# First cross attention: a projection's seven tiles spread over four periods of each half in place of five

## The chip, the cores and the metric

One core of one Trainium2 chip runs the whole program. The metric is the device time of one execution in microseconds (us). The engines are named by their jobs: TensorE (PE in the profile, PEld for its weight loads) multiplies and transposes, VectorE (DVE) and ScalarE (ACT) do element-wise work, GpSimd (POOL) splits numbers here, and SyncE (SP) issues the transfers (DMAs). Each engine takes its own instructions in the order of the program and waits on semaphores for the others.

## What the reference computes

Six layers work on 128 rows `x` of 256 values; the change touches the first alone, a cross attention with 16 heads of 16 values against 12,544 rows of context:

```
q = split_heads(layernorm(x) @ Wq + bq)
k = split_heads(ctx @ Wk + bk);  v = split_heads(ctx @ Wv + bv)
scores = where(mask == 0, -1e12, q @ k.T / sqrt(16))
x = x + merge_heads(softmax(scores) @ v) @ Wo + bo
```

After it come a local attention, a feed-forward layer with routed experts, a second cross attention (16 heads of 64 values, the same context), a linear attention and a second routed layer.

## The kernel before

The context is worked in 14 **blocks** of 896 rows (7 tiles of 128). A block has 16 **periods**, one for each head; `Cross.period` (line 105) writes down which groups of work a period holds, and every engine's program is made from that one list, so the order is the same on all of them. The softmax is online: a running maximum and rescaled sums.

In period h TensorE first issues the scores of head h (`scores`, line 1312), then the period's groups, and in four periods of a block a weighted sum (`weighted`, line 1336), which is probabilities times values for four heads: heads 0 to 3 in period 7, 4 to 7 in period 10, 8 to 11 in period 15, and 12 to 15 in period 2 of the next block. VectorE copies an odd key group, takes the masked maximum of head h (line 855), and then does its share of the groups. ScalarE first takes the exponential of head h - 1 (line 701), and only then does its share of the groups of period h (`period`, line 705).

The groups are these. A **natural** group projects one tile of 128 context rows to keys and values for eight heads (`project_keys`, line 1274): seven matmuls into a bank of a ring of three PSUM banks, a leading copy by ScalarE (rounded to 16 bits, line 663) and a trailing copy by VectorE (the rest, line 823), which sets the bank free. Seven naturals make one **half**: periods 2 to 6 project the second eight heads of the same block, periods 10 to 14 the first eight heads of the next block. A **keys** group turns the finished naturals for two heads (`turn_keys`, line 1288); it is copied out by ScalarE (line 677) when its number is even and by VectorE (line 840) when it is odd. The first keys group of each half, in periods 7 and 15, waits until all seven naturals of its half have had their trailing copies. A **probs** group transposes a head's probabilities, a **context** group the next context rows, a **factors** group the factors of rescaling (period 2 and 10, with VectorE's updates of `den` on lines 872 and 879).

A group claims the bank that the group three places before it in the list has set free (`claim`, line 1249; `banks`, line 52). What of a period stands in which order is decided by these lines:

```python
        if h % 8 != 2:
            return keys + nat[0:1] + turned[0:1] + nat[1:2] + turned[1:2] + ([] if last else self.context_at(h))
        factors = [("factors", h // 8 - 1)] if not (kind == "first" and h == 2) else []
        return keys + turned + factors + nat
```

Of ten heads (`sent`: 0 to 4 and 8 to 12) the probabilities are not turned by TensorE. GpSimd splits them into a leading and a trailing part (`halves`, line 608: a cast on line 618, a difference on line 620), once the exponential of that head is done, one head after the other; then SP issues a transposing transfer for each (line 474), and the weighted sum waits for its landing (line 1348). The second cross attention is made of the same class `Cross` with no sent heads; its key turns go by transfers.

Of the kernel before, what the change touches and what calls it, by code (L numbers as in the profile page):

```python
# [29 lines left out]
class Cross:  # L30
# [63 lines left out]

    def natural_at(self, h):

        tiles = {2: (0,), 3: (1, 2), 4: (3,), 5: (4, 5), 6: (6,)}
        return (1 if h < HEADS // 2 else 0), tiles.get(h % (HEADS // 2), ())

    def context_at(self, h):  # L100
# [1555 lines left out]
```

## Time and profile before

| | us |
|---|---|
| median of 3 runs | 1909.38 |
| lowest and highest of them | 1905.83 and 1915.31 |
| profiled execution, its own time | 1913.85 |
| its span, first to last instruction | 1912.1 |

The rows further down are of that profiled execution; times in them are us from the start of its span, and the start of a row is followed by its duration. A bracket tells how long the engine stood idle before the row and what ended that. The first cross attention's blocks lie between 44.8 and 654 us; the block shown is the seventh, and its period 0 begins with VectorE's maximum at 309.09.

### The profile page before, as it was taken

To read this page: it belongs to the slowest core of one execution; us is meant where nothing else is said; L and a number is where in the kernel's file an instruction comes from. 1 tells how busy PE (TensorE), PEld (TensorE's weight loads), DVE (VectorE), ACT (ScalarE), POOL (GpSimd) and SP (SyncE) were. 2 spreads that over 40 slices of the span, in tenths; PEclk is the share of its full clock that TensorE was granted. 3 is DMA by queue.
4 is the path that set the end of the run, shared out by engine and by line. 5 is a ranking of instruction groups with operands and counts; after the bars stand their busy time and mean duration, and the time that the engine had idled before them with its cause. 6 is when DMAs were issued, how large, how long until landed. Compare 5 with 4: busy or idle time off the path is not lost.

```text
span 1912.1 us, 48723 instructions
## 1 busy us (share of the span) xinstructions
PE 1632.2 (85%) x17765; PEld 1136.6 (59%) x17765; DVE 1387.3 (73%) x2857; ACT 1154.2 (60%) x2365; POOL 442.4 (23%) x353
## 2 busy tenths in 40 slices
PE   4888888888888647966999999999999999985798
PEld 2555555555555436843666666666666666664688
DVE  4888888998889743044888888888888888884100
ACT  2777777777777611213767677677677676771222
POOL 2777766777766500000000000000000000000000
PEclk9999999999999766977999999999999999996799
DMA  5565555565554423703433433333334333230376
GB/s 165 129 141 137 134 134 125 138 143 135 139 136 106 98 88 151 242 0 75 81 84 72 77 74 80 86 71 73 80 74 91 71 69 80 55 106 22 129 268 222
DMA packets 508954, 209.34 MB, mean 109 GB/s; under 512 B 465418, under 2 KB 496612, under 8 KB 508644
## 3 DMA queue, kind: packets, MB, share of 16 engines
q1 hardware_dynamic: 508900, 208.61, 43.9%
q8 instruction: 35, 0.57, 0.1%
q14 instruction: 19, 0.16, 0.0%
HBM read 92.83 MB, written 0.13 MB: 49 GB/s over the span
## 4 chain that ended last, share of the span: by engine, by line
PE 52%; DVE 17%; issue 16%; DMA 8%; ACT 4%; POOL 2%; DVEq 1%; SPq 1%; ACTq 0%; POOLq 0%
PE ps_ring L1282 9%; PE ps_s L1332 8%; PE ps_o L1362 8%; PE ps_o L1282 5%; PE ps_s L1239 4%; PE ps_ring L1233 4%; DVE probsT L823 3%; PE ps_o L1233 3%; DMA wout<-in_L_ffn_W_dram 3%; PE ps_o L1465 3%; DMA win<-vals 2%; DVE blkmax L858 2%; DVE vals L823 2%; DVE den L872 2%; PE ps_ring L1270 1%
## 5 line engine op out<-in xcount | busy, mean ns | idle before, releaser
L1282 PE MATMUL ps_ring<-w,ctxT 128*128 128x256 f16 (+1 forms) x1512 | 290.5, 329 | 2.2 <-DVE vals L823 1.4
L858 DVE TENSOR_REDUCE blkmax<-ps_s 128x1 f32<-128x896 f32 x224 | 243.3, 1086 | 38.9 <-PE ps_s L1332 34.4
L823 DVE SCALAR_TENSOR_TENSOR probsT<-ps_ring,probsT 128x384 f16<-128x384 f32 (+1 forms) x406 | 241.6, 609 | 23.3 <-ACT probsT L663 23.2
L855 DVE CUSTOM_DVE_ANT_0 masked_s<-ps_s,mask_add,negprev 128x896 f32<-128x896 f32 x224 | 256.6, 1146 | 0.0
L663 ACT ACTIVATE probsT<-ps_ring 128x384 f16<-128x384 f32 (+1 forms) x406 | 210.8, 537 | 46.7 <-PE ps_ring L1233 45.7
L701 ACT ACTIVATE probs<-ps_s,negcur 128x896 f32<-128x896 f32 x224 | 226.8, 1013 | 8.4 <-DVE negcur L860 8.3
L663 ACT ACTIVATE vals<-ps_ring 128x256 f16<-128x256 f32 (+1 forms) x252 | 121.4, 487 | 158.8 <-PE ps_ring L1282 119.5
L1362 PE MATMUL ps_o<-probsT,vals 128*64 128x128 f16 (+1 forms) x7840 | 208.2, 221 | 9.2 <-DMA probsT<-win 6.3
L1362 PEld LDWEIGHTS ps_o<-probsT,vals 128*64 128x64 f16 (+1 forms) x7840 | 180.7, 105 | 39.0 <-issue 39.0
L1282 PEld LDWEIGHTS ps_ring<-w,ctxT 128*128 128x128 f16 x1512 | 141.6, 98 | 99.0 <-DVE vals L823 2.1
L823 DVE SCALAR_TENSOR_TENSOR vals<-ps_ring,vals 128x256 f16<-128x256 f32 (+1 forms) x252 | 137.5, 554 | 58.3 <-ACT vals L663 54.4
L1282 PE MATMUL ps_o<-w,ctxT 128*128 128x256 f16 (+1 forms) x840 | 162.5, 330 | 7.8 <-DVE vals L823 5.1
L1233 PE MATMUL ps_ring<-ident,probs 128*128 128x128 f32 x1050 | 162.7, 275 | 2.6 <-ACT probs L701 1.8
L1233 PEld LDWEIGHTS ps_ring<-ident,probs 128*128 128x128 f32 x1050 | 127.0, 141 | 31.2 <-DVE vals L823 7.0
L823 DVE SCALAR_TENSOR_TENSOR probsT<-ps_o,probsT 128x512 f16<-128x512 f32 (+1 forms) x210 | 132.6, 631 | 17.3 <-ACT probsT L663 17.3
L663 ACT ACTIVATE probsT<-ps_o 128x512 f16<-128x512 f32 (+1 forms) x210 | 116.8, 556 | 37.4 <-PE ps_o L1233 37.4
L1012 DVE SCALAR_TENSOR_TENSOR X<-ps_o,comb,X 128x256 f32<-128x256 f32 x24 | 11.6, 484 | 171.8 <-PE ps_o L1465 171.8
L701 ACT ACTIVATE probs<-masked_s,negcur 128x896 f32<-128x896 f32 x112 | 116.9, 1044 | 29.9 <-DVE negcur L855 29.8
L1332 PE MATMUL ps_s<-kT,q 128*128 128x512 f16 x448 | 125.1, 362 | 7.3 <-DVE negcur L855 4.6
L701 ACT ACTIVATE wout<-masked_s,negcur 128x896 f32<-128x896 f32 x112 | 116.5, 1040 | 23.2 <-DVE negcur L855 22.4
L1332 PE MATMUL ps_s<-win,q 128*128 128x512 f16 x448 | 105.7, 360 | 18.6 <-DMA win<-vals 17.6
L663 ACT ACTIVATE vals<-ps_o 128x256 f16<-128x256 f32 (+1 forms) x140 | 68.3, 488 | 87.1 <-PE ps_o L1282 62.9
(317 smaller groups left out, 2811.8 us busy)
## 6 DMA issues: line engine op xcount, KB each, us to landing
ctx_nat<-in_ctx_dram SPq DMA_DIRECT2D x28, 896.0 KB, 4.6
win<-in_L_ffn_W_dram SPq DMA_DIRECT2D x16, 1024.0 KB, 4.9
wout<-in_L_ffn_W_dram SPq DMA_DIRECT2D x16, 1024.0 KB, 7.2
win<-in_L_ffn_W_in_dram SPq DMA_DIRECT2D x8, 1024.0 KB, 5.0
wout<-in_L_ffn_W_out_dram SPq DMA_DIRECT2D x8, 1024.0 KB, 7.3
mask_raw<-in_mask_Bx1xSxS_ik_dram SPq DMA_DIRECT2D x14, 448.0 KB, 3.4
vals<-in_L_xattn_Wkv_dram SPq DMA_DIRECT2D x1, 2048.0 KB, 11.2
probsT<-win SPq DMA_TRANSPOSE x112, 3.5
```

Source lines behind the costliest of these rows:

```text
L663: act.activation(dst, src, ACT.Copy, scale=scale).then_inc(L.high, 1)
L701: act.activation(whole(L, k), src, ACT.Exp, bias=negcur[:, k:k + 1], scale=-1.0 if L.masked else 1.0, accum_out=rowsum[:, k:k + 1]).then_i ...
L823: dve.scalar_tensor_tensor(out=dst, in0=src, scalar=scale, in1=lead, op0=ALU.mult, op1=ALU.subtract).then_inc(L.ring_free[bank], 1)
L855: dve.tensor_tensor_reduce(masked_s[:, n, :], s, mask_add[:, :], 1.0, negprev[:, h:h + 1], ALU.add, ALU.min, negcur[:, h:h + 1]).then_inc( ...
L858: dve.tensor_reduce(blkmax[:, h:h + 1], s, AX.X, ALU.max).then_inc(L.blkmax, 1)
L872: dve.tensor_tensor(den[:, heads], den[:, heads], by_row(L)[:, heads, 0], ALU.mult)\
L1233: ins = pe.transpose(dst[:, t * P:(t + 1) * P], src[:, t * P:(t + 1) * P], ident[:, :])
L1239: ins = pe.matmul(dst, lhs(c), rhs(c), start=c == 0, stop=c == chunks - 1)
L1282: ins = pe.matmul(dst, ctxT[:, x, c, t * P:(t + 1) * P], w16[:, c, y, half * w:(half + 1) * w], start=i == 0, stop=i == len(passes) - 1 an ...
L1332: ins = pe.matmul(ps_s[:, 1024 * n + t0 * P:1024 * n + t1 * P], q16[:, h, i, :], k[:, t0 * P:t1 * P], start=i == 0, stop=i == passes - 1)
L1362: ins = pe.matmul(ps_o[k * L.width:(k + 1) * L.width, start:start + P], stationary(L, t, head, v), probsT[:, head % L.slots, p, t * P:(t + ...
L1465: ins = pe.matmul(ps_o[:, (j % 2) * 512:(j % 2) * 512 + D], hT[:, j % 2, m, :], wout[:, j, m, :], start=m == 0, stop=m == HT - 1)
```

## The change

```diff
     def natural_at(self, h):
-        tiles = {2: (0,), 3: (1, 2), 4: (3,), 5: (4, 5), 6: (6,)}
+        tiles = {2: (0, 1), 3: (2, 3), 4: (4, 5), 5: (6,)} if self.sent else {2: (0,), 3: (1, 2), 4: (3,), 5: (4, 5), 6: (6,)}
         return (1 if h < HEADS // 2 else 0), tiles.get(h % (HEADS // 2), ())
```

In the first cross attention (the one with sent heads) a half's seven naturals stand 2, 2, 2 and 1 in periods 2 to 5 instead of 1, 2, 1, 2 and 1 in periods 2 to 6. No instruction is added or taken away. In the list, natural 3 and the keys group of period 4 (or 12) change places, and with that their banks; all other groups keep their place among the groups, while the scores, maxima and exponentials stand at other points between them. The second cross attention keeps its list.

## Rows read from the trace of the kernel before

**Rows 1.** Busy time by engine in one block of the loop (windows view).

```profile
309.10:353.25 44.15, 37.46 (x536) 24.46 (x535) 39.41 (x96) 34.58 (x70) 31.18 (x22) 1.00 0.56 135
```

**Rows 2.** Timeline of VectorE in that block: maxima of period 0, here and next; key copy.

```profile
309.09 1.15 DVE L855 CUSTOM_DVE_ANT_0 masked_s<-ps_s,mask_add,negprev 128x896 f32<-128x896 f32 x1
...
352.70 0.62 DVE L840 COPY kT<-ps_ring 128x896 f16<-128x896 f16 x1 [0.84 <-PE ps_ring L1306]
353.25 1.15 DVE L855 CUSTOM_DVE_ANT_0 masked_s<-ps_s,mask_add,negprev 128x896 f32<-128x896 f32 x1
```

**Rows 3.** Timeline of TensorE: weighted sums of periods 7 and 15.

```profile
328.99 0.97 PE L1362 MATMUL ps_o<-probsT,vals 128*32 128x128 f16 x56
...
350.34 0.96 PE L1362 MATMUL ps_o<-probsT,vals 128*32 128x128 f16 x56 [0.20 <-DMA probsT<-win]
```

**Rows 4.** Waits over the 14 blocks (44.8 to 654 us): total us, times, longest.

```profile
DVE probsT L823 <- ACT probsT L663: 32.6, 27, 1.3
...
POOL win L618 <- ACT wout L701: 9.6, 13, 0.7
...
PE ps_o L1362 <- DMA probsT<-win: 3.9, 13, 0.9
```

**Rows 5.** Timeline of SP: transpose of head 11.

```profile
346.68 1.48 SPq L474 DMA_TRANSPOSE probsT<-win  x1
```

**Rows 6.** Line L474 in the block: the transposes' time from issue to landing.

```profile
DMA to landing us min/median/max: 3.4/3.4/4.4
```

**Rows 7.** Timeline of GpSimd in the block: halves of heads 1, 10 and 11.

```profile
315.60 1.89 POOL L620 TENSOR_TENSOR win<-probs,win 128x896 f16<-128x896 f32 x1
...
340.76 0.93 POOL L618 CAST win<-wout 128x896 f16<-128x896 f32 x1 [0.74 <-ACT wout L701]
...
344.62 1.89 POOL L620 TENSOR_TENSOR win<-wout,win 128x896 f16<-128x896 f32 x1
```

**Rows 8.** Timeline of ScalarE, periods 10 and 11: leading copy of a tile, exponential of head 10.

```profile
339.19 0.38 ACT L663 ACTIVATE vals<-ps_o 128x256 f16<-128x256 f32 x1 [1.26 <-PE ps_o L1285]
339.48 1.03 ACT L701 ACTIVATE wout<-masked_s,negcur 128x896 f32<-128x896 f32 x1
```

**Rows 9.** Timeline of VectorE, periods 5 to 7.

```profile
323.09 0.08 DVE L855 DVE_READ_ACCUMULATOR2_ANT negcur<- 128x1 f32 x1
323.32 0.76 DVE L823 SCALAR_TENSOR_TENSOR vals<-ps_ring,vals 128x256 f16<-128x256 f32 x2
324.00 1.15 DVE L855 CUSTOM_DVE_ANT_0 masked_s<-ps_s,mask_add,negprev 128x896 f32<-128x896 f32 x1
...
325.07 0.42 DVE L823 SCALAR_TENSOR_TENSOR vals<-ps_o,vals 128x256 f16<-128x256 f32 x1
...
327.76 0.69 DVE L823 SCALAR_TENSOR_TENSOR probsT<-ps_ring,probsT 128x512 f16<-128x512 f32 x1 [1.20 <-ACT probsT L663]
```

**Rows 10.** Timeline of ScalarE, periods 7 and 15: exponential, key copy, leading copy, mask.

```profile
325.26 1.04 ACT L701 ACTIVATE wout<-masked_s,negcur 128x896 f32<-128x896 f32 x1 [0.41 <-DVE negcur L855]
...
326.33 0.92 ACT L677 ACTIVATE kT<-ps_ring 128x896 f16<-128x896 f16 x1
327.14 0.59 ACT L663 ACTIVATE probsT<-ps_ring 128x512 f16<-128x512 f32 x1
...
350.93 1.85 ACT L685 ACTIVATE mask_add<-mask_raw 128x896 f32<-128x896 f32 x1
```

**Rows 11.** Timeline of TensorE, period 7: first transpose of the key turn.

```profile
325.54 0.23 PE L1299 MATMUL ps_ring<-ident,vals 128*128 128x128 f16 x1 [1.24 <-DVE vals L823]
```

**Rows 12.** Timeline of TensorE, periods 2 and 3: two tiles of the projection back to back.

```profile
315.99 0.82 PE L1282 MATMUL ps_o<-w,ctxT 128*128 128x256 f16 x6
...
316.89 0.83 PE L1282 MATMUL ps_ring<-w,ctxT 128*128 128x256 f16 x6
```

**Rows 13.** Timeline of VectorE: den update of period 2, den update of period 10.

```profile
315.80 1.72 DVE L879 TENSOR_TENSOR den<-den,rowsum 128x8 f32<-128x8 f32 x1
...
340.31 0.15 DVE L879 TENSOR_TENSOR den<-den,rowsum 128x8 f32<-128x8 f32 x1
```

## The prediction

> **What bounds the kernel now.** I name the exponential of head h exp h, VectorE's maximum max h, the natural groups n0 to n6. The windows view comes first: in a block of 44.15 us VectorE is busy for 39.4, TensorE for 37.5, ScalarE for 34.6, GpSimd for 31.2, and TensorE's granted clock is 1.00, the upper of its two levels [rows 1]. No engine is full, so the block's length is set by a chain that changes engines: from max 0 to the next block's max 0 are 353.25 - 309.09 = 44.16 us [rows 2]. The waits over the whole loop show how evenly the blocks repeat: one that is 0.74 long in this block stands there 13 times with 9.6 us in all [rows 4], so what a block gains or loses counts 12 to 14 times.
>
> The chain is read backwards from the block's end. VectorE stands idle for 0.84 us before the key copy that opens the next block, released by TensorE's key turn [rows 2]. That turn stands behind the scores of head 0 and the weighted sum of heads 8 to 11 (period 15). This sum begins at 350.34, after 0.20 us of idleness that a transfer ended [rows 3]; over the loop a weighted sum waits 13 times for a transfer [rows 4]. The transfer is head 11's: issued at 346.68 [rows 5], landed 3.4 later [rows 6], at 350.1. It was issued as soon as GpSimd had split head 11 (344.62 + 1.89 = 346.51), and GpSimd works without a pause from head 10 on, which it begins at 340.76 after idling 0.74 us for exp 10 [rows 7]; that is the wait with the 13 equal places [rows 4]. And exp 10 begins at 339.48, not when its maximum is there, but behind the leading copy of n0, for which ScalarE idled 1.26 us [rows 8]. So in the second half of a block **exp 10, two splits, a transfer, the weighted sum and the key turn** set the start of the next block, with no slack.
>
> In the first half there are two waits on the path. VectorE idles 1.20 us in period 7 for ScalarE's leading copy of head 5 [rows 9], once in each of 27 halves [rows 4]. That copy follows ScalarE's key copy, and this follows exp 6 [rows 10]. TensorE's key turn, in front of the key copy, waited 1.24 us for n6's trailing copy [rows 11].
>
> **The change part by part.** Nothing is issued more or less often, no DMA is moved, and neither SP's nor GpSimd's list changes; what changes is what stands in front of what.
>
> *Second half: n1 moves ahead of exp 10.* ScalarE does exp 10 at the head of period 11. Before, one leading copy (n0) stood in period 10; now two do, and the second can start only when TensorE has finished n1. TensorE now does n1 right after n0, and two naturals back to back begin 316.89 - 315.99 = 0.90 us apart [rows 12]. So n1's leading copy starts at 339.19 + 0.90 = 340.09, and exp 10, which begins 0.29 after the copy in front of it [rows 8], at 340.38 in place of 339.48: **0.90 us later**. Behind it wait GpSimd's head 10 (its 0.74 of idleness becomes 1.64), head 11 in the same train, SP's transfer, the weighted sum and VectorE's key copy. No link has room. Exp 11, for which head 11's split could wait as well, needs max 11 alone and is over before GpSimd is through with head 10. The weighted sum already starts 0.2 late. So the whole 0.90 reaches the next block. Its bounds are 0.70 (if TensorE would have needed its idle 0.20 anyway) and 0.91. The last block projects nothing in its second half, so there are 13: 13 x 0.90 = 11.7 us.
>
> *First half: the same move delays exp 2* by 0.9, and with it GpSimd's heads 2 and 3 by at most that. The weighted sum of period 7 covers it: from head 10's split to head 11's landing were 350.1 - 340.76 = 9.3 us, so head 3, whose train passes head 2 at 315.60 + 1.89 = 317.49 [rows 7], lands at about 326.8, and its weighted sum begins at 328.99 with no wait [rows 3]. Of these 2.2 us, 1.3 are left; were they gone, each further 0.1 would cost 14 x 0.1.
>
> *First half: n6 moves ahead of max 6.* VectorE does n6's trailing copy before max 6 instead of after it. One such copy takes (324.00 - 323.32) / 2 = 0.34 us. Against it, VectorE no longer waits for n4 and n5, whose leading copies now come a period earlier: the hole between 323.09 and 323.32 closes (0.23) [rows 9]. Max 6 ends 0.1 us later, and so do exp 6, the key copy and head 5's leading copy [rows 10], for which VectorE waits anyway: +0.1 us. The key turn on TensorE now comes over 1 us earlier, but the key copy stands behind exp 6 on ScalarE, which ends at 325.26 + 1.04 = 326.30 and has the copy right behind it at 326.33 [rows 10]. So the earlier turn buys 0.03 at most. Bounds: +0.34 (the hole does not close) and -0.21 (VectorE's own list ends that much earlier, and ScalarE follows). I take +0.1 in 13 blocks (the opening block is set by another chain): 1.3 us.
>
> *The opening of a block.* In the second half, too, one trailing copy moves ahead, so ScalarE comes out of period 15 some 0.34 us later, where VectorE is 0.9 later; I estimate that exp 0, and GpSimd's first split behind it, come up to 0.1 us earlier against VectorE than now. VectorE's second update of `den` takes 1.72 us there and ends when GpSimd's difference does, at 315.60 + 1.89 = 317.49 [rows 7, 13], so it ends up to 0.1 earlier too: -0.1 in 12 blocks, -1.2 us; bounds 0 and -0.2. Here a rule of the Trainium skill bears (SBUF — State Buffer, "Who interferes with whom"): a VectorE instruction with two SBUF inputs contends with a GpSimd instruction that reads SBUF, and the one issued second waits until the first is done. The trace agrees: the same update takes 0.15 us where GpSimd is idle [rows 13].
>
> *Sum:* 11.7 + 1.3 - 1.2 = 11.8, say 12 us. The profiled execution's own 1913.85 us (span 1912.1) would become 1926. It stands 4.5 us above the median, 1909.38, which would become **1921.4**. With all bounds at one end the sum runs from 13 x 0.70 - 13 x 0.21 - 12 x 0.2 = 4.0 to 13 x (0.91 + 0.34) = 16.3 us.
>
> **The rivals.** *The late transfer is hidden after all (no change).* Were some other work to cover the weighted sum of period 15, VectorE's next limit would be ScalarE's mask copy, which ends at 350.93 + 1.85 = 352.78 [rows 10], 0.47 before max 0. With that copy some 0.35 later there is about 0.1 to gain in a half, which the first half's 0.1 takes back: 1909.4. For it: the wait was only 0.20. Against it: GpSimd idles for exp 10 in all 13 blocks [rows 4]. Chance 0.20.
>
> *The key turn decides (faster).* If the key copies of periods 7 and 15 followed TensorE's turn rather than the exponential, 1.1 us of the turn's wait would come back in each of 14 first halves: 1909.4 - 15.4 = 1894. It decides from the point where the exponential ends clearly before the turn; turn and exponential now end together, within 0.03 us, which speaks for it a little, but exp 6 itself does not become earlier. Chance 0.06.
>
> *GpSimd and VectorE fall in another step.* Should the order of GpSimd and VectorE at the `den` update tip over, one update of 1.72 would cost 0.15 [rows 13], 1.57 less in 12 blocks: 1921.4 - 18.8 = 1902.6. It decides from a shift of over 1.5 us between the two, and I expect 0.1. Chance 0.03. (This is the rule of the Trainium skill's page named above, taken the other way.)
>
> *More than forecast.* The hole in period 5 stays, and the block's opening gives nothing back: 16.3 us, 1925.7. Chance 0.03.
>
> *The change does nothing,* since the new deal holds only where there are sent heads; the first cross attention has ten, so this is no more than 0.01, at 1909.4.
>
> **How the numbers follow.** The forecast keeps 0.67. About 0.5% (9.5 us) is what a measurement of this kernel can tell from no change; the forecast is 2.5 us beyond that, and its own spread, with that of three runs (1905.8 to 1915.3), leaves about one time in seven short of it. Slower: 0.86 x 0.67 + 0.03 = 0.61. Faster by over 0.5%: 0.06, and 0.01 from the third rival. The rest, 0.32, is the same. The range takes in the forecast with its bounds and the no-change case, and leaves out the fast ends: 1908.5 to 1927. The forecast's own range is 1914 to 1927.
>
> **What would show it.** Right: a block of about 45.0 us; exp 10 starting behind two leading copies; GpSimd idle about 1.6 us before head 10; the weighted sum of period 15 idle for over 1 us on a transfer; VectorE's wait of 1.20 in periods 7 and 15 still there. Wrong: GpSimd's wait before head 10 unchanged, or a first half that is shorter by more than 0.2 us.

## The result, and the profile after

The changed kernel takes 1954.95 us (median of 4 runs, 1947.98 to 1961.61) where the kernel before took 1912.14 (4 runs, 1905.83 to 1915.31): ratio 1.0228, 95% interval 1.0181 to 1.0274. The direction is the one forecast, the size is three and a half times the forecast: +43 us instead of +12, outside the range. The profiled execution took 1955.71 us with a span of 1954.0, 41.9 more than before. The seventh block now runs from VectorE's max 0 at 327.84 to the next at 375.62 and takes 47.79 us in place of 44.15: +3.64. Up to VectorE's max 0 of the 14th block the kernel is 44.2 us later than before (662.33 for 618.14); the rest behind it is 2.3 shorter.

**What came as forecast: the queue.** ScalarE's timeline shows the leading copies of n0 and n1, and exp 10 behind the second:

```profile
359.49 0.38 ACT L663 ACTIVATE vals<-ps_o 128x256 f16<-128x256 f32 x1 [1.26 <-PE ps_o L1285]
360.41 0.38 ACT L663 ACTIVATE vals<-ps_ring 128x256 f16<-128x256 f32 x1 [0.54 <-PE ps_ring L1285]
360.69 1.03 ACT L701 ACTIVATE wout<-masked_s,negcur 128x896 f32<-128x896 f32 x1
```

The copies are 0.92 apart; exp 10 begins 0.28 after the second, where it was 0.29 after the only one [rows 8]. GpSimd's timeline, head 10's cast:

```profile
361.98 0.93 POOL L618 CAST win<-wout 128x896 f16<-128x896 f32 x1 [1.66 <-ACT wout L701]
```

Its idleness of 0.74 [rows 7] is now 1.66. The waits over the loop (total us, times, longest) say the same, against [rows 4]:

```profile
DVE probsT L823 <- ACT probsT L663: 37.9, 27, 1.4
...
POOL win L618 <- ACT wout L701: 30.4, 26, 1.7
...
PE ps_o L1362 <- DMA probsT<-win: 26.3, 14, 2.8
...
PE ps_ring L1270 <- ACT kT L677: 16.2, 13, 1.3
```

GpSimd's waits for such an exponential have gone from 13 to 26, since head 2 now waits for exp 2 as head 10 does for exp 10; the weighted sum's wait for the transfer has grown from 3.9 to 26.3; and the last row is all but new: TensorE waits for ScalarE's key copy 13 times, where before it did so once, for 0.2. VectorE's timeline, with the wait in period 7, the key copy that opens the next block, and both maxima of period 0 (to be set beside [rows 2, 9]):

```profile
327.84 1.15 DVE L855 CUSTOM_DVE_ANT_0 masked_s<-ps_s,mask_add,negprev 128x896 f32<-128x896 f32 x1
...
346.56 0.69 DVE L823 SCALAR_TENSOR_TENSOR probsT<-ps_ring,probsT 128x512 f16<-128x512 f32 x1 [1.41 <-ACT probsT L663]
...
375.07 0.62 DVE L840 COPY kT<-ps_ring 128x896 f16<-128x896 f16 x1 [2.44 <-PE ps_ring L1306]
375.62 1.15 DVE L855 CUSTOM_DVE_ANT_0 masked_s<-ps_s,mask_add,negprev 128x896 f32<-128x896 f32 x1
```

**What the forecast did not have: TensorE's clock.** The wait before the key copy was 0.84 and is 2.44. That is 1.60 more, where the queue gave 0.9. The windows view of the block, and of the stretches around its two weighted sums (duration, busy time of PE, PEld, DVE, ACT and POOL with their instructions, then the granted clock, the DMA share and GB/s):

```profile
327.80:375.60 47.80, 40.22 (x537) 26.21 (x536) 39.55 (x95) 35.16 (x69) 31.21 (x22) 0.93 0.52 125
...
344.00:346.00 2.00, 0.85 (x7) 0.61 (x7) 1.15 (x3) 1.90 (x4) 2.00 (x3) 1.00 1.01 229
346.00:348.00 2.00, 1.35 (x7) 0.79 (x8) 1.44 (x3) 1.39 (x4) 2.00 (x1) 0.87 0.62 142
348.00:349.70 1.70, 1.70 (x58) 1.50 (x58) 0.87 (x2) 1.51 (x3) 0.88 (x1) 0.50 0.46 102
...
370.00:371.50 1.50, 0.00 (x0) 0.00 (x0) 0.10 (x3) 1.50 (x5) 0.57 (x1) 0.96 0.63 141
371.50:373.30 1.80, 1.73 (x57) 1.56 (x58) 1.12 (x2) 1.80 (x2) 0.00 (x0) 0.50 0.89 203
```

The granted clock is 1.00 over the whole block before [rows 1]. Now it stands at 0.50, the lower of TensorE's two levels (1.2 instead of 2.4 GHz), in two stretches, each behind one in which TensorE did little, and each falls on a weighted sum. TensorE has the same work (537 matmuls for 536) and is busy 2.8 us longer with it. Its timeline, with the key turn, the context transposes, the weighted sum and the scores in periods 7 and 8, then the same in periods 15 and 0:

```profile
343.01 0.22 PE L1299 MATMUL ps_ring<-ident,vals 128*128 128x128 f16 x1
...
346.09 0.66 PE L1270 MATMUL ps_ring<-ident,ctx_nat 128*128 128x128 f32 x4 [1.24 <-ACT kT L677]
347.30 0.77 PE L1270 MATMUL ps_ring<-ident,ctx_nat 128*128 128x128 f32 x3 [0.56 <-DVE probsT L823]
348.00 1.69 PE L1362 MATMUL ps_o<-probsT,vals 128*32 128x128 f16 x56
349.62 0.93 PE L1332 MATMUL ps_s<-kT,q 128*128 128x512 f16 x2
...
371.57 1.68 PE L1362 MATMUL ps_o<-probsT,vals 128*32 128x128 f16 x56 [1.80 <-DMA probsT<-win]
373.19 0.93 PE L1332 MATMUL ps_s<-kT,q 128*128 128x512 f16 x2
```

A weighted sum takes 1.69 and 1.68 instead of 0.97 and 0.96 [rows 3]. Its idleness is also placed differently. The key turn of period 7 no longer waits (1.24 before, [rows 11]); the context transposes behind it do, for ScalarE, 1.24. In period 15 the 1.09 in front of the key turn, in TensorE's timeline of the kernel before, and the 0.20 in front of the weighted sum have become one stretch of 1.80:

```profile
348.48 0.23 PE L1299 MATMUL ps_ring<-ident,vals 128*128 128x128 f16 x1 [1.09 <-DVE vals L823]
```

From max 0 to max 8 and from there to the next max 0 the block's halves went from 22.50 and 21.65 to 24.05 and 23.73.

### The profile page after: what moved, and what is told of

The parts are those of the page before. It is cut to its first block, busy times and chain, and to the rows that moved or that the text cites. A ratio compares the mean times of both kernels' runs of the same rounds, so it can differ in the third digit from the quotient of the medians.

```text
span 1954.0 us, 48735 instructions
## 1 busy us (share of the span) xinstructions
PE 1661.8 (85%) x17765; PEld 1155.5 (59%) x17765; DVE 1386.4 (71%) x2857; ACT 1161.3 (59%) x2365; POOL 443.0 (23%) x353
## 4 chain that ended last, share of the span: by engine, by line
PE 56%; DVE 14%; issue 11%; DMA 9%; POOL 4%; ACT 4%; SPq 1%; DVEq 0%; ACTq 0%; POOLq 0%
PE ps_ring L1282 10%; PE ps_o L1362 9%; PE ps_s L1332 9%; PE ps_o L1282 6%; PE ps_s L1239 4%; PE ps_ring L1233 4%; DVE probsT L823 3%; POOL win L620 3%; DMA probsT<-win 3%; PE ps_o L1233 3%; DMA wout<-in_L_ffn_W_dram 3%; PE ps_o L1465 2%; DMA win<-vals 2%; DVE blkmax L858 2%; POOL win L618 2%
## 5 line engine op out<-in xcount | busy, mean ns | idle before, releaser
L1362 PE MATMUL ps_o<-probsT,vals 128*64 128x128 f16 (+1 forms) x7840 | 224.4, 236 | 33.3 <-DMA probsT<-win 30.6
L1362 PEld LDWEIGHTS ps_o<-probsT,vals 128*64 128x64 f16 (+1 forms) x7840 | 194.8, 113 | 64.8 <-issue 64.8
L1332 PE MATMUL ps_s<-kT,q 128*128 128x512 f16 x448 | 133.1, 382 | 11.9 <-DVE negcur L855 10.9
```

Of the source, the lines that this page charges most:

```text
L1332: ins = pe.matmul(ps_s[:, 1024 * n + t0 * P:1024 * n + t1 * P], q16[:, h, i, :], k[:, t0 * P:t1 * P], start=i == 0, stop=i == passes - 1)
L1362: ins = pe.matmul(ps_o[k * L.width:(k + 1) * L.width, start:start + P], stationary(L, t, head, v), probsT[:, head % L.slots, p, t * P:(t + ...
```

## The experiments

Theory A: per block the queue costs 0.98, and the clock the other 2.65, each half by the idleness that it has itself. Rival B: there is one root, the second half's late transfer, and the first half's fall follows from it. Times stand against the kernel before on the same chip. A *fall* below is a stretch at the lower clock in a half, counted in the one profiled execution of a kernel over the twelve blocks that follow the first and are whole; the kernel before has none there. Other executions of a kernel can have more falls or fewer: the profiled ones of e3 and e5 were the fastest of theirs (1919.75 and 1918.48).

**The new deal in first halves only (e1), and in second halves only (e2).**

```diff
-... 5: (6,)} if self.sent else {2: (0,), ...
+... 5: (6,)} if self.sent and h < HEADS // 2 else {2: (0,), ...     # e1
+... 5: (6,)} if self.sent and h >= HEADS // 2 else {2: (0,), ...    # e2
```

> The new deal in the first half of each block alone (periods 2 to 5); the second half is dealt as before. The changed kernel's block is 47.79 us against 44.15: 1.55 more in the first half, 2.08 more in the second. Theory A (each half has its own fall of TensorE's granted clock, caused by where TensorE idles in that half): the first half still falls to the lower level in period 7 and costs 1.55 a block, the second is as before: 1910 + 14 x 1.55 = about 1932 us, block 45.7. Rival B (the late transfer of the second half is the root, and the first half only falls with it): no fall, blocks of 44.2 us, about 1911.

> The new deal in the second half of each block alone (periods 10 to 13). Theory A: exponential 10 is 0.9 later, the weighted sum of period 15 idles 1.8 us on its transfer, TensorE falls to the lower level there and only there: 2.08 a block, 1910 + 13 x 2.08 = about 1937, block 46.2. Rival B: as the changed kernel, both halves fall, block 47.8 and about 1955. Third: the queue alone, no fall, 0.94 a block, 1922.

e1: 1913.23 against 1911.54, ratio 1.001 (0.9998 to 1.0023). First halves take 22.55 (+0.05), but for one that falls and takes 23.94. TensorE's timeline in two neighbouring blocks of e1, the same place in each:

```profile
283.90 0.66 PE L1270 MATMUL ps_ring<-ident,ctx_nat 128*128 128x128 f32 x4 [1.23 <-ACT kT L677]
285.12 0.55 PE L1270 MATMUL ps_ring<-ident,ctx_nat 128*128 128x128 f32 x3 [0.55 <-DVE probsT L823]
285.59 0.96 PE L1362 MATMUL ps_o<-probsT,vals 128*32 128x128 f16 x56
...
328.10 0.66 PE L1270 MATMUL ps_ring<-ident,ctx_nat 128*128 128x128 f32 x4 [1.23 <-ACT kT L677]
329.31 0.90 PE L1270 MATMUL ps_ring<-ident,ctx_nat 128*128 128x128 f32 x3 [0.56 <-DVE probsT L823]
330.15 1.69 PE L1362 MATMUL ps_o<-probsT,vals 128*32 128x128 f16 x56
```

The waits are alike to 0.01 us; one weighted sum runs at the upper level and the other at the lower. So the idleness of period 7 makes a fall possible and does not bring it each time, and theory A, which had each half fall by itself, is wrong in that. e2: 1924.38 against 1911.54, ratio 1.0064 (1.0047 to 1.0080), less than A expected too. Its second halves take 22.52 and 22.57 where none falls (+0.87 and +0.92, the queue alone) and up to 23.74 where one does, in 10 of 12 (24.20 in the second block, of which more under e5), and the low stretch begins at another place from block to block. Where it reaches about 1 us or more into the next block's opening, period 2 there takes 3.02 us instead of 4.31; VectorE's second update of `den` there:

```profile
278.48 0.57 DVE L879 TENSOR_TENSOR den<-den,rowsum 128x8 f32<-128x8 f32 x1
```

It was 1.72 [rows 13], and the first half is 0.84 shorter. That is the prediction's third rival, at about half its price. In the first profile of the changed kernel it does not come about; in its second (e0) it does so in 2 of 12 blocks, also behind a low stretch (update 0.56 and 0.57, first half 22.37 for 22.55).

**Other deals: 1, 2, 2, 2 over periods 2 to 5 (e3); 2, 1, 1, 2, 1 over periods 2 to 6 (e4).**

```diff
-        tiles = {2: (0, 1), 3: (2, 3), 4: (4, 5), 5: (6,)} if self.sent else ...
+        tiles = {2: (0,), 3: (1, 2), 4: (3, 4), 5: (5, 6)} if self.sent else ...         # e3
+        tiles = {2: (0, 1), 3: (2,), 4: (3,), 5: (4, 5), 6: (6,)} if self.sent else ...  # e4
```

> Deal 1, 2, 2 and 2 over periods 2 to 5: the last tile is in period 5 as in the changed kernel (early key turn), but only one tile stands in period 2 and 10, so exponential 10 is not delayed. The queue part of my prediction says: second half without the 0.94, GpSimd waits 0.74 for exponential 10 as before. Theory A: if the early key turn leaves TensorE idle late in the half, the clock falls in the first half (+1.5 a block, 1931) and perhaps in the second. Rival B: no late transfer, no fall, 1908 to 1912.

> Deal 2, 1, 1, 2 and 1 over periods 2 to 6: two tiles in period 2 and 10, so exponential 10 is 0.9 late, but the last tile and the key turn stay in period 6 and 7. Queue part: GpSimd waits 1.6 us before head 10, the weighted sum of period 15 is 0.9 late, +0.94 in 13 second halves, 1922 with no fall of the clock. Theory A adds 1.1 a block in the second half if TensorE's wait there is what lets the clock fall (1937), and leaves the first half alone. Rival B: both halves fall, near 1955.

e4, which keeps the two naturals of periods 2 and 10 and the last one's old place: 1927.94, ratio 1.0081 (1.0058 to 1.0103). Its second halves take 22.5 (+0.87) with no fall at all, though the transfer is as late as in the changed kernel. TensorE, period 15 of e4:

```profile
223.60 0.23 PE L1299 MATMUL ps_ring<-ident,vals 128*128 128x128 f16 x1 [1.09 <-DVE vals L823]
...
226.44 0.96 PE L1362 MATMUL ps_o<-probsT,vals 128*32 128x128 f16 x56 [1.18 <-DMA probsT<-win]
```

The idleness lies in two pieces there and not in one of 1.80. So in these twelve blocks a late transfer alone brought no fall; that the key turn has moved away from in front of it belongs to it. First halves of e4 fell in 8 of 12, which A did not expect: there the key turn waits 1.65 for n6's copy (1.24 before). e3, whose periods 2 and 10 are as before: 1924.65, ratio 1.0073 (1.0055 to 1.0091); two falls in all, first half +0.2, second +0.35. GpSimd's wait before head 10 is 0.74 there as before, so with exp 10 unmoved a deal that ends a period sooner still costs; which copy sets that in the second half is shown with the points of the prediction below, for the first half it stays open.

**Keeping TensorE busy (e5 in both periods, e6 in 15 alone, e7 in 7 alone).** Matmuls of 128 columns stand behind the transposes of probabilities in period 7 (19) and 15 (28). Nobody reads their products, and the weighted sum that follows writes over them. The lines left out below make TensorE wait, ahead of them, for the release of that memory for which the weighted sum waits anyway. The rest is the changed kernel, unaltered.

```diff
+                        n = {7: 19, 15: 28}.get(h, 0) if L is L0 and r == 1 else 0
+                        if n:
...
+                            for _ in range(n):
+                                pe.matmul(ps_o[:, h // 8 * 256:h // 8 * 256 + P], ident16[:, :], ident16[:, :],
+                                          start=True, stop=True)
```

> The changed kernel with filler for TensorE, whose results nobody reads: behind the transposes of period 7 there are 19 matmuls of 128 columns (about 1.0 us), behind those of period 15 there are 28 (about 1.5 us), where it idles 1.24 and 1.80 us for others. Nothing that anyone waits for is moved. Theory A (the queue costs 0.98 a block, the lower clock the other 2.65): no fall, blocks of 45.1 to 45.2, about 1911 + 13 = 1924 us. Rival (the lower clock only accompanies waits that would be there anyway): no gain, about 1955.

> The filler in period 15 alone. If the first half falls for reasons of its own, each block keeps the fall of period 7 and its 1.5 us: 1924 + 13 x 1.5 = 1943. If, as with the new deal in first halves alone (one fall in 13 blocks), the first half's idling alone seldom brings a fall, about 1924 to 1928, blocks mostly 45.2.

> The changed kernel with the filler in period 7 alone; TensorE still idles 1.8 us before the weighted sum of period 15. If the second half falls by itself: blocks of 45.1 + 1.1 = 46.2 in most blocks, 1911 + 13 x 2.1 = about 1938 us. If its fall needs that of the first half, 1924 as with both fillers.

e5: 1923.98 against 1910.93, ratio 1.0067 (1.0048 to 1.0086), as A expected. The windows view of a block of e5, and TensorE's timeline in periods 7 and 15:

```profile
315.44:360.49 45.05, 39.96 (x583) 27.04 (x582) 39.56 (x96) 35.01 (x70) 31.20 (x22) 1.00 0.55 132
```

```profile
332.31 1.22 PE L1393 MATMUL ps_o<-ident 128*128 128x128 f16 x19
333.70 0.66 PE L1270 MATMUL ps_ring<-ident,ctx_nat 128*128 128x128 f32 x4 [0.17 <-ACT kT L677]
...
335.40 0.96 PE L1362 MATMUL ps_o<-probsT,vals 128*32 128x128 f16 x56
...
355.72 1.73 PE L1393 MATMUL ps_o<-ident 128*128 128x128 f16 x28
357.66 0.96 PE L1362 MATMUL ps_o<-probsT,vals 128*32 128x128 f16 x56 [0.21 <-DMA probsT<-win]
```

2.95 us of added work, and the block is 2.7 us shorter than in the changed kernel: the granted clock is 1.00 throughout, no half falls, and both weighted sums are back at 0.96. What the forecast lacked is gone from these blocks, and what is left is near the forecast: first halves of 22.55 to 22.57 and second halves of 22.47 to 22.56, that is +0.05 and +0.87. The weighted sum of period 15 begins 14.22 us after max 10, against 14.25 in the changed kernel: the same transfer sets it, and only the clock is another. Against this the changed kernel's halves lost 24.05 - 22.55 = 1.50 and 23.73 - 22.52 = 1.21 to the clock. The second block of e5 is apart: its second half takes 24.38 without a fall (21.84 before). Head 11's transfer, issued 1.0 us later than before, took 5.29 us to land there and not 3.67, and the weighted sum waited 2.09 for it in spite of the filler; why it took longer no run shows.

e6: 1929.76, ratio 1.0102 (1.0073 to 1.0131): second halves fall once, in the second block, where TensorE still waited 3.01 us behind the filler; first halves fall in 4 of 12. e7: 1929.46, ratio 1.0092 (1.0067 to 1.0117): first halves never fall, second halves in 9 of 12. So B is wrong as well: a first half can fall with the second one kept up, and the other way round. But with the other kept up each fell less often in these single executions: the first in 4 blocks against 12 and 8 in the two of the changed kernel, the second in 9 against 12 and 11, which is little.

**The queue by itself: ScalarE's exp 2 and exp 10 ahead of the last leading copy (e9 in the changed kernel, e10 in the kernel before).** In periods 3 and 11 the leading copy of n1 (e9) or n0 (e10) is done after the exponential.

```diff
                 exps(L, b, h - 1, kind)
+                for _, half, t in [g for g in L.period(h - 1, kind) if g[0] == "natural" and g[2] in (1,)] \
+                        if L is L0 and h % 8 == 3 else []:
+                    naturals(L, half, (t,), lambda g: L.at(b, g))
...
-                    if g[0] == "natural":
+                    if g[0] == "natural" and not (L is L0 and h % 8 == 2 and g[2] in (1,)):
```

> The changed kernel's deal and TensorE order, but on ScalarE exponentials 2 and 10 go ahead of the leading copy of the half's second tile. My cause for the late transfer (exponential 10 behind that copy) says: GpSimd waits 0.7 us before head 10 as in the kernel before, the weighted sum of period 15 idles at most 0.3 on its transfer, and there is no fall in the second half; 1908 to 1914 us. If the lateness comes from elsewhere (the matmuls themselves, the banks), the wait stays above 1.4 us and the time at 1925 to 1955.

> The kernel before with its old deal; only on ScalarE exponentials 2 and 10 go ahead of the leading copy of the half's first tile. Exponential 10 starts about 1.1 us earlier, GpSimd's wait of 0.74 before head 10 goes, and the transfer lands 0.7 earlier. If that transfer sets the block's end, the weighted sum of period 15 loses its wait of 0.2 to 0.3: 13 x 0.2 to 0.3 = 3 to 4 us faster, 1908. If it does not, no change.

e9: 1920.89 against 1910.93, ratio 1.0052 (1.0034 to 1.0070). GpSimd in e9, the casts of heads 10 and 11, and TensorE's weighted sum of period 15:

```profile
347.04 0.93 POOL L618 CAST win<-wout 128x896 f16<-128x896 f32 x1 [0.74 <-ACT wout L701]
...
350.23 0.93 POOL L618 CAST win<-wout 128x896 f16<-128x896 f32 x1 [0.29 <-ACT wout L701]
```

```profile
356.95 0.96 PE L1365 MATMUL ps_o<-probsT,vals 128*32 128x128 f16 x56 [1.20 <-DMA probsT<-win]
```

The wait before head 10 is 0.74 again, as before the change: what had made it longer is n1's leading copy. Head 11 now waits 0.29 for exp 11 instead, since VectorE does n0's and n1's trailing copies before max 11. The transfer wait is 1.20 in place of 1.80, where at most 0.3 was expected. Most of it is not lateness: the weighted sum begins 13.64 us after max 10, 0.33 later than before the change, and the 1.09 that stood in front of the key turn is now in this wait. Second halves take 22.13 and do not fall; first halves fall in 3 of 12.

e10: 1917.55 against 1910.93 (12 runs and 26), ratio 1.0029 (1.0014 to 1.0044), a little slower where 1908 or no change was expected. The exponential comes early and GpSimd has no wait before head 10. VectorE's second update of `den` in period 10, GpSimd's cast beside it (the lines of VectorE and TensorE are 3 further down in e9 and e10), and TensorE in period 15:

```profile
344.30 0.61 DVE L882 TENSOR_TENSOR den<-den,rowsum 128x8 f32<-128x8 f32 x1
```

```profile
343.97 0.93 POOL L618 CAST win<-wout 128x896 f16<-128x896 f32 x1
```

```profile
354.52 0.96 PE L1365 MATMUL ps_o<-probsT,vals 128*32 128x128 f16 x56
...
356.37 0.23 PE L1302 MATMUL ps_ring<-ident,vals 128*128 128x128 f16 x1 [0.18 <-DVE probsT L826]
```

The update takes 0.61 instead of 0.15 and ends at 344.91, when the cast does (343.97 + 0.93 = 344.90): +0.46, which is all of what the block gains in length (44.60 for 44.15). The Trainium skill's "SBUF — State Buffer", in "Who interferes with whom", has the VectorE instruction with two SBUF inputs wait for the GpSimd one that was issued first; this trace agrees. And the weighted sum of period 15 has lost its wait of 0.20 without any gain, as period 15 takes 4.90 us as before.

**The changed kernel once more, on another chip (e0).**

> The changed kernel once more, with a new profile. Theory A: again both halves of nearly every block fall to TensorE's lower level (blocks of 47.8), 1948 to 1961 us. If the falls are a chance of single executions, some blocks of this profile stand at 45.1 and the time spreads from 1925 to 1960.

1948.71 against 1910.96, ratio 1.0196 (1.0159 to 1.0234). Here first halves fell in 8 of 12 and second halves in 11 of 12, where the first profile had 12 and 12. Blocks took 46.05 to 47.67 us until three in a row reached 47.76 to 47.80, with both halves fallen in each. In the first profile all of the twelve have that length but the first (48.43).

## Why the prediction was wrong, point by point

**The step that failed** is the sentence that takes TensorE's granted clock of 1.00 as a row about the kernel before and goes on from there: no term of the sum, no bound and no rival had a price for it, and every TensorE duration of the trace before was carried over. The change moves TensorE's idleness, which the prediction itself forecast (over 1 us before the weighted sum of period 15, a key turn over 1 us earlier), and did not ask what follows. What followed is 1.50 + 1.21 = 2.71 us a block at the lower clock, 32.5 of the 42 us in twelve blocks; e5 gives it back and leaves 13. That 13 stands so near the forecast's 12 is in part luck: the second block's slow transfer adds 1.6 that nobody forecast, and the term for the block's opening is not there. The Trainium skill describes such a mechanism in "TensorE: Matmul & The Clock Gate", section "HAM oscillation — how this bites in real kernels": where matmuls come in bursts with waits for transfers between them, the clock can drop in the wait and the next burst starts at half speed, again and again. The trace agrees in that the weighted sum behind the 1.80 wait takes 1.68 instead of 0.96, in every one of these blocks; it differs in that a first half with one and the same waits in e1 fell once in twelve.

**Second half, +0.90.** Right in its links (two leading copies, GpSimd's wait 1.66, transfer, weighted sum) and in size: the weighted sum begins 14.25 us after max 10 instead of 13.31, and the half grows by 0.87 where no clock falls (e2, e4, e5). That "no link has room" was not quite so. The key turn at the block's end has a second releaser; these are VectorE's last trailing copy in period 15 of the kernel before, and TensorE's turn:

```profile
351.31 0.55 DVE L823 SCALAR_TENSOR_TENSOR probsT<-ps_ring,probsT 128x384 f16<-128x384 f32 x1
```

```profile
351.91 0.23 PE L1299 MATMUL ps_ring<-ident,vals 128*128 128x128 f16 x1
```

The copy ends at 351.86 and the turn begins 0.05 later. Two chains end there together, the transfer's and that of exp 14, ScalarE's copies and VectorE's; the trace puts no wait on the turn, so the reading of the chain backwards went along one of them only. e10 shows it: without the transfer wait the turn waits for that copy. So the mask copy that the first rival held to be the next limit is not. In e3 too the turn is released by VectorE's copy, 0.26 after TensorE was ready:

```profile
356.02 0.23 PE L1299 MATMUL ps_ring<-ident,vals 128*128 128x128 f16 x1 [0.26 <-DVE probsT L823]
```

**First half, +0.1.** +0.05. The key copy stayed behind exp 6, VectorE's wait stayed (1.20 to 1.41), the weighted sum of period 7 waits for no transfer. The early key turn gained nothing, so the rival in which it decides fell. What it did was to leave TensorE without work behind it.

**Block's opening, -0.1.** Not there: period 2 is 4.31 us long in e2 in blocks without a low stretch in front, as before.

**What stays open** is what decides whether a given half falls. Not the waits of that half alone (e1), nor the other half alone (e6, e7). Where TensorE's wait right before the weighted sum of period 15 was 1.77 to 1.88 us (2.66 to 2.75 in the second block; the changed kernel, e0, e2, e7), second halves fell in 9 to 12 of 12 blocks; where it was 1.12 to 1.46 (e3, e4, e9), in none, nor in e4's second block with 1.86. That both halves fall in every block once the block has reached 47.8 us looks as if the loop and the clock came into step: in the first profile 25 low stretches in a row begin 23.89 us apart, two to a block of 47.79, while in e2 they begin at another place of the block each time. No run here changed the block's length alone to test it.

## What to carry to other kernels

A granted clock of 1.00 in the profile holds for the idleness that stands there now: when a change moves waits of TensorE, price the matmuls behind each gathered wait at both levels, here 0.97 and 1.69 us for 56 of them, and make the lower level a rival of its own. When a chain is read backwards, look at every step for a second releaser that ends within 0.1 us; a wait of 0.20 that the profile names may be worth nothing. Where a clock loss is suspected, filler matmuls in the idle time tell it from a queue in one run.

## What was not expected of the hardware

- TensorE's granted clock fell behind idle stretches of only 1.24 and 0.56 us or of 1.80 us; 19 and 28 more matmuls in them kept it up.
- The same waits, to 0.01 us, were followed by either level (e1), and the same kernel fell in 24 of 24 halves in one execution and in 19 of 24 in another (e0).
- An update of 128x8 values on VectorE took 0.15 us with GpSimd idle, 0.57 (e2) or 0.61 (e10) beside its cast and 1.72 beside its difference.
